# Moving the weights of layer three ahead of layer one's loop, and the last group of layer one into layer two

**Profile.** The page is one execution under the profiler, slowest core; times in us unless marked ns, Lnnn a source line. Parts: engine busy times, 40 slices in busy tenths (PEclk is TensorE's granted clock), DMA queues, the critical chain, the costliest instruction groups (busy, mean ns, idle before and its releaser), DMA issues.

```text
span 1457.2 us, 27811 instructions
## 1 busy us (share of the span) xinstructions
PE 1397.3 (96%) x9561; PEld 1186.5 (81%) x9561; DVE 1075.0 (74%) x2017; ACT 978.5 (67%) x1826; POOL 467.6 (32%) x494
## 2 busy tenths in 40 slices
PE   4999979999999999999999999999998999999997
PEld 2666669888888888888888888888887888888886
DVE  3799999856665766756766667667577898898895
ACT  4888876655665656656566555666557888888885
POOL 2599978700000100100100001001014665665664
PEclk9999989999999999999999999999998999999998
DMA  9100000000000000000000000000000000000000
GB/s 310 39 0 0 0 1 1 1 1 1 0 1 0 0 0 0 0 0 0 0 0 0 0 0 0 0 0 1 1 1 9 23 22 29 22 22 29 22 26 33
DMA packets 23087, 21.63 MB, mean 15 GB/s; under 512 B 3329, under 2 KB 22145, under 8 KB 23041
## 3 DMA queue, kind: packets, MB, share of 16 engines
q1 hardware_dynamic: 23040, 21.05, 4.4%
HBM read 12.66 MB, written 8.39 MB: 14 GB/s over the span
## 4 chain that ended last, share of the span: by engine, by line
PE 62%; issue 15%; POOL 12%; DVE 7%; ACT 2%; POOLq 0%; DVEq 0%; ACTq 0%
PE l_pR L975 18%; PE l_pH L975 18%; PE l_pZ L975 9%; POOL l_logit L1546 7%; PE l_pT L1017 6%; PE l_pT L985 3%; POOL x_stream L1558 2%; DVE l_stats L186 1%; DVE x_stream L832 1%; PE l_pW L320 1%; PE l_pT L1000 1%; POOL rstd L207 1%; PE l_pT L1379 1%; DVE l_yT_lo L822 1%; DVE l_u L588 1%
## 5 line engine op out<-in xcount | busy, mean ns | idle before, releaser
L204 POOL TENSOR_TENSOR l_ve<-l_mv,eps 128x4 f32<-128x4 f32 x32 | 15.9, 497 | 759.6 <-DVE l_mv L196 759.4
L1546 POOL TENSOR_TENSOR l_logit<-l_logit,l_top 128x512 f32<-128x512 f32 x128 | 132.0, 1042 | 68.7 <-DVE l_top L1591 60.9
L1186 DVE TENSOR_TENSOR l_aT_lo<-l_pT,l_aT_hi 128x512 fp32r<-128x512 f32 x94 | 63.6, 690 | 120.7 <-ACT l_aT_hi L1104 120.7
L1586 DVE TENSOR_TENSOR l_logit<-l_pS,mask 128x512 f32<-128x512 f32 x128 | 84.8, 683 | 43.3 <-PE l_pS L1365 43.2
L1194 DVE TENSOR_TENSOR l_d<-l_hv,l_hT 128x1024 f32<-128x1024 f32 x48 | 59.3, 1235 | 74.4 <-ACT l_hv L1114 74.0
L1114 ACT ACTIVATE l_hv<-l_pH,bh 128x512 f32<-128x512 f32 x96 | 66.2, 689 | 68.0 <-PE l_pH L975 68.0
L1120 ACT ACTIVATE l_hT_hi<-l_hT 128x512 fp32r<-128x512 f32 x64 | 39.5, 634 | 103.3 <-DVE l_hT L1202 103.3
L1489 ACT ACTIVATE l_prob<-l_logit 128x512 f32<-128x512 f32 x128 | 80.3, 631 | 29.5 <-POOL l_logit L1546 27.0
L1017 PEld LDWEIGHTS l_pT<-adjT,l_nat 128*128 128x128 f32 x752 | 90.0, 191 | 5.4 <-issue 2.9
L1104 ACT ACTIVATE l_aT_hi<-l_pT 128x512 fp32r<-128x512 f32 x94 | 54.2, 593 | 59.3 <-PE l_pT L1017 59.3
L1017 PE MATMUL l_pT<-adjT,l_nat 128*128 128x128 f32 x752 | 92.0, 275 | 0.0
(11 more groups left out here) (259 smaller groups left out, 4548.3 us busy)
## 6 DMA issues: line engine op xcount, KB each, us to landing
x_stream<-in_x SPq DMA_DIRECT2D x16, 512.0 KB, 8.6
out<-x_stream SPq DMA_DIRECT2D x32, 256.0 KB, 2.1
l_raw_w<-in_L_gnn_w_w SPq DMA_DIRECT2D x3, 512.0 KB, 7.4
l_raw_u<-in_L_gnn_u_w SPq DMA_DIRECT2D x2, 256.0 KB, 8.0
a_bc<-in_L_gnn_a SPq DMA_DIRECT2D x1, 256.0 KB, 4.4
W<-in_L_gnn_W SPq DMA_DIRECT2D x1, 256.0 KB, 4.9
l_L_gnn_Wq<-in_L_gnn_Wq SPq DMA_DIRECT2D x1, 256.0 KB, 7.3
l_L_gnn_Wk<-in_L_gnn_Wk SPq DMA_DIRECT2D x1, 256.0 KB, 6.9
```

Of the source, the lines that this page charges most:

```text
L1186: dve.tensor_tensor(aT[1][:, k, :], pT[k][:], aT[0][:, k, :].bitcast(F32), ALU.subtract).then_inc(a_lo_ready, 1)
L1546: pool.tensor_tensor(logit[:, r], logit[:, r], bcast(top[:, r], N), ALU.subtract).then_inc(shifted, 1)
L1586: dve.tensor_tensor(logit[:, r], pS[r][:].rearrange("p (m n) -> p m n", n=N), bcast_mid(c.mask[:], M), ALU.add).then_inc(masked, 1)
```

**Old kernel.**

| what | value |
|---|---|
| median of 3 runs | 1457.73 us (1453.46 to 1459.32) |
| the profiled execution, its own time | 1458.98 us |
| its span in the trace | 1457.2 us |
| TensorE matmul busy | 1397.3 us (96%) |
| TensorE weight load busy | 1186.5 us (81%) |
| VectorE busy | 1075.0 us (74%) |
| ScalarE busy | 978.5 us (67%) |
| GpSimd busy | 467.6 us (32%) |
| shares of the chain that ended last | TensorE 62%, issue 15%, GpSimd 12%, VectorE 7%, ScalarE 2% |

**Task.**

```python
h = relu(layernorm(x)); x = x + attention_over_adj(h, W, a, beta)        # layer one: softmax, then elu(att @ h + beta * h)
h = relu(layernorm(x)); x = x + (adj @ h) @ weight + bias                # layer two
h = relu(layernorm(x)); x = x + gated(h, w3, w4, w5, u3, u5)             # layer three: three gated steps
h = relu(layernorm(x)); x = x + multi_head(h, Wq, Wk, Wv, Wo)            # layer four: 8 heads, masked by adj
```

**Patch.** The gated weights are loaded ahead of most of x, summed, transposed and split before the loop of layer one, and TensorE waits for the last split in group 0 of the loop. Layer two's own weight (W1) is split in groups 1 and 2. The weights of layer four (Wq, Wk, Wv, Wo) are split in layer two: the rounded parts on ScalarE in its first four groups, the rests on GpSimd in its last four. The engines' loops of layer one, but GpSimd's, end after group 14; the attention, the elu, the residual and the statistics of group 15, and the last steps of group 14, are interleaved with the first groups of layer two. Of the last two groups the clip at zero, and of the last group the scaling by beta, go back to GpSimd. PSUM banks are dealt out anew.

```diff
-def over_groups(eng, body, peel=2):
+def over_groups(eng, body, peel=2, end=G):
 
...
-    for g in range(G - peel, G):
+    for g in range(G - peel, end):
...
-        pT = [bank("pT0"), bank("pT1")]
+        pT = gth.banks
+        pS, pP = bank("pS"), bank("pP")
         pW = [bank("pW0"), bank("pW1")]
-        pS, pP = gth.banks
         pO = [bank("pO0"), bank("pO1")]
-        next_y = [pS, pP]
-        turned = [pT[0], pT[1], pW[0], pW[1], pT[0]]
...
+        def fold_bv(pe):
+
+            pe.wait_ge(straight_landed, 4 * 16)
+            pe.wait_ge(bv_wide_ready, C)
+            pe.wait_ge(hw_ready, G * 2)
+            for k in range(C):
+                last = pe.matmul(pW[0][:, 0:D], bv_wide[:, k, :], wo_raw[:, k, :], start=(k == 0),
+                                 stop=(k == C - 1))
+            last.then_inc(c.bv_out_ready, 1)
...
+        def straight_highs(act, n):
+            act.wait_ge(straight_landed, 4 * 16)
+            _, raw, (hi, _) = straight[1 + n]
+            act.activation(hi[:], raw[:], ACT.Copy).then_inc(c.straight_hi, 1)
+
+        def straight_lows(pool, n):
+            _, raw, (hi, lo) = straight[1 + n]
+            pool.wait_ge(c.straight_hi, n + 1)
+            pool.tensor_tensor(lo[:], raw[:], hi[:].bitcast(F32), ALU.subtract).then_inc(c.straight_lo, 1)
...
+        def out_statistics(dve, g):
+            dve.wait_ge(x_ready, g + 1)
+            norm_statistics(dve, c, norm_out, g)
+            norm_moments(dve, c, norm_out, g)
+
         def sync_program(sp):
+            for k, w in [*u_raw.items(), *reversed(w_raw.items())]:
+                sp.dma_start(w[:], rows_of(t[f'L2_gnn_{k}_w'])).then_inc(gated_landed, 16)
+            for g in range(AHEAD, AHEAD + 4):
                 load_x(sp, t, c, g)
...
-            def turn_weights(some):
-
-                for n in some:
-                    if n < 2:
-                        pe.wait_ge(gated_landed, len(gated) * 16)
-                        pe.wait_ge(hT_ready, G * C)
-                    elif n < 4:
-                        pe.wait_ge(sums_ready, 4)
-                        pe.wait_ge(hw_ready, G * 2)
-                    else:
-                        pe.wait_ge(gated_lo, 1)
+            def turn_weights():
+
+                for n in range(len(gated)):
+                    pe.wait_ge(gated_landed, len(gated) * 16)
+                    if n >= 2:
+                        pe.wait_ge(sums_ready, (1, 2, 4)[n - 2])
+                    if n >= 3:
+                        pe.wait_ge(gated_lo, n - 2)
...
+                if isinstance(g, int) and g == 0:
+                    pe.wait_ge(gated_lo, len(gated))
+                turn_probs(pe, g)
                 if exists(g + 1):
                     scores(g + 1)
                     project(g + 1, 1 - p)
-                if isinstance(g, int) and g >= G - 2:
-                    turn_weights((0, 1) if g == G - 2 else (2, 3))
-                attend(g, p)
+                attend(pe, g, p)
...
-            over_groups(pe, body)
-            turn_weights((4,))
-
-            pe.wait_ge(straight_landed, len(straight) * 16)
-            pe.wait_ge(bv_wide_ready, C)
-            pe.wait_ge(gated_lo, 3)
...
-            pe.wait_ge(gth.h_ready, GB)
-            pe.wait_ge(lrelu_ready, G)
-            pe.wait_ge(probT_ready, G)
...
+            turn_weights()
+            over_groups(pe, body, end=G - 1)
...
+                elif g + 3 - G < 2:
+                    next_norm(g + 3 - G)
...
-                    if isinstance(g, int) and g == G - 2:
-
-                        act.wait_ge(hw_ready, G * 2)
-                        act.activation(bhw[1][:], hw[1][:], ACT.Copy, scale=c.beta[:]
-                                       ).then_inc(last_bhw_ready, 1)
                     probs(g + 1)
...
-                if isinstance(g, int) and g >= G - 4:
-                    split_straight(g - G + 4)
-                if isinstance(g, int) and g == G - 1:
-                    split_straight(4)
-                if isinstance(g, int) and g >= G - 2:
-                    take_weights((0, 1) if g == G - 2 else (2, 3))
+                if isinstance(g, int) and g == 1:
+                    act.wait_ge(w1_landed, 16)
+                    act.activation(c.W1[0][:], w1_raw[:], ACT.Copy).then_inc(w1_hi, 1)
...
+            take_weights()
+            over_groups(act, body, peel=4, end=G - 1)
...
-                if exists(g, G - 2):
-
-                    pool.wait_ge(u_ready, g * GB + GB)
-                    need(pool, ex_ready, g)
-                    settle(pool, c.settled_pool)
-                    pool.tensor_scalar(low[:], u[:], 0.0, None, ALU.min).then_inc(low_ready, 1)
+                pool.wait_ge(u_ready, g * GB + GB)
+                need(pool, ex_ready, g)
+                settle(pool, c.settled_pool)
+                pool.tensor_scalar(low[:], u[:], 0.0, None, ALU.min).then_inc(low_ready, 1)
                 if exists(g + AHEAD):
                     norm_factors(pool, c, norm_in, g + AHEAD)
-                if exists(g + 1, G - 1):
+                if exists(g + 1):
                     scale_hw(g + 1, 1 - p)
-                if isinstance(g, int) and g >= G - 2:
-                    low_straight((0, 1, 2) if g == G - 2 else (3, 4))
-                if not isinstance(g, int) or g > 0:
+                if isinstance(g, int) and g == 2:
+                    pool.wait_ge(w1_hi, 1)
+                    pool.tensor_tensor(c.W1[1][:], w1_raw[:], c.W1[0][:].bitcast(F32), ALU.subtract
...
-                if isinstance(g, int) and g >= G - 2:
-                    clip(g)
...
-                if isinstance(g, int) and g == G - 4:
-                    sum_halves('w3')
-                    sum_halves('w4')
-                elif isinstance(g, int) and g == G - 3:
-                    sum_halves('w5')
-
-                    dve.wait_ge(sums_ready, 2)
-                    dve.tensor_tensor(w_raw['w3'][:, :, 0:D], w_raw['w3'][:, :, 0:D], w_raw['w4'][:, :, 0:D],
-                                      ALU.subtract).then_inc(sums_ready, 1)
-                elif isinstance(g, int) and g >= G - 2:
-                    low_weights((0, 1) if g == G - 2 else (2, 3))
-
...
             leaky_scores(0)
             mask_scores(0)
             maxima(0)
-            over_groups(dve, body, peel=PEEL)
-            elu(G - 1)
-            residual(G - 1)
-            dve.wait_ge(x_ready, G)
-            norm_statistics(dve, c, norm_out, G - 1)
-            norm_moments(dve, c, norm_out, G - 1)
-            low_weights((4,))
-            dve.wait_ge(biases_landed, biases * 16)
-            dve.wait_ge(bv_out_ready, 1)
-            dve.tensor_tensor(c.bias3[:], pW[0][:, 0:D], c.bias3[:], ALU.add).then_inc(bias3_ready, 1)
+            for k in ('w5', 'w4', 'w3'):
+                sum_halves(k)
+            dve.wait_ge(sums_ready, 3)
+            dve.tensor_tensor(w_raw['w3'][:, :, 0:D], w_raw['w3'][:, :, 0:D], w_raw['w4'][:, :, 0:D],
+                              ALU.subtract).then_inc(sums_ready, 1)
+            low_weights()
+            over_groups(dve, body, peel=PEEL, end=G - 1)
...
+                if isinstance(g, int) and g == 2:
+                    behind.elu_exp(act, G - 1)
                 if exists(g + 2):
                     normed(g + 2, p)
                 if exists(g + 1):
                     take_y(g + 1, 1 - p)
-
-            act.wait_ge(behind.x_ready, G)
+                if isinstance(g, int) and g < 4:
+                    behind.straight_highs(act, g)
+
             take_y(0, 0)
+            behind.take_probT(act, G - 1)
+            behind.elu_exp(act, G - 2)
             over_groups(act, body, peel=4)
 
...
                 pool.wait_ge(h_ready, g * GB + GB)
                 xg = c.x[:, bass.ds(g * GB, GB), :]
                 pool.tensor_tensor(xg, xg, bcast_mid(c.bias1[:], GB), ALU.add).then_inc(biased, 1)
+                if isinstance(g, int) and g in (2, 4):
+                    norm_factors(pool, c, behind.norm, G - 3 + g // 2)
+                if isinstance(g, int) and g >= G - 4:
+                    behind.straight_lows(pool, g - G + 4)
                 if not isinstance(g, int) or g > 0:
                     norm_factors(pool, c, norm, g - 1)
 
-            over_groups(pool, body)
+            over_groups(pool, body, peel=6)
...
+                if isinstance(g, int) and g == 0:
+                    pe.wait_ge(behind.hT_ready, G * C)
                 if isinstance(g, int) and g == 1:
-                    pe.wait_ge(behind.gated_lo, 5)
+                    pe.wait_ge(behind.lrelu_ready, G)
+                    pe.wait_ge(behind.probT_ready, G)
...
             def project(g, p):
                 if isinstance(g, int) and g == 0:
-                    pe.wait_ge(behind.straight_lo, 5)
+                    pe.wait_ge(behind.w1_lo, 1)
                     pe.wait_ge(behind.bias3_ready, 1)
+                    pe.wait_ge(behind.hw_ready, G * 2)
+                if isinstance(g, int) and g == 1:
```

(166 more changed lines are left out.)

90 lines of the change are left out of this document (12 added, 78 removed).

**Outcome.** Run time stayed within half a per cent, up by 0.31%.

| kernel | median | ratio to the kernel before (95%) |
|---|---|---|
| before, 9 runs | 1458.49 us (1453.46 to 1459.32) | |
| changed, 9 runs beside it | 1462.43 us (1460.23 to 1464.77) | 1.0031 (1.0020 to 1.0042) |
| changed, unaltered, timed again, 11 runs | 1462.48 us (1460.01 to 1464.53) | 1.0022 (1.0012 to 1.0033) |

The account below looks back on a forecast made before the run. It took VectorE, with GpSimd close behind, to bound layer one and TensorE layer two. A loop 4 to 4.5 us later, a projection some 10 us earlier and slower first groups left 2 to 5 us: 1454 us, between 1446 and 1462.

Parts of the forecast that it names:

- The loop of layer one was to start 4 to 4.5 us later: Start of layer one: transposes ahead of the loop make the whole loop 4 to 4.5 us later, with no slack.
- The wait for a bank to be emptied: Before layer one's loop: two of five transposes must wait for ScalarE and VectorE to empty their banks; no separate size.
- the forecast 36.2: Before layer one's loop: ScalarE begins on the transposes only after group 0, at about 36.2 us.
- the forecast 38.5: Start of layer one: the loop's first matmul at about 38.5 us instead of 34.08.
- Nine VectorE operations of 0.66 us and two clips, about 8 us: End of layer one: this work leaves the crowded stretch, about 8 us, and TensorE no longer idles from 200 to 205.
- The first projection of layer two was to come some 10 us earlier: Hand-over to layer two: its first projection starts some 10 us earlier than at 212.35, even with the later loop.
- Of that lead 2 to 5 us were to be left by the end of the first four groups: Layer two: after its first four groups 2 to 5 us of lead are left, kept by the TensorE-bound rest.
- four groups at 6.7 to 7.1 us instead of 4.6: Layer two's first four groups: some 10 us of VectorE work from layer one's end lengthens each from 4.6 to 6.7-7.1 us.
- GpSimd's clip and bias: Start of layer two: group 15's clip stands ahead of GpSimd's first bias of 2.4 us, so the first residual comes late.
- the forecast 1454: Whole kernel: predicted 1454 us, between 1446 and 1462; faster by over 0.5% with chance 0.24.

**Why the prediction was wrong.**

**The main cause.** The change loses 5.3 us at the start of layer one's loop and wins back only 2.3 us where layer one hands over to layer two. The loss: the five weight transposes now stand ahead of the loop and share three banks of PSUM. TensorE waits 2.21 us for VectorE to empty one, then runs the matmuls of group 1's rows in 3.22 us instead of 1.88. From group 0's row maximum to group 1's first operation VectorE takes 15.6 us, not 10.3, and layer one has nothing that makes this up. With a bank for each transpose that time fell back to 10.59 us, layer three started at 286.67 us instead of 290.98 and 292.91 in two profiles of the change, and the median fell from 1462.48 to 1459.86 us. The win: from the scores of layer one's last group to layer three's first matmul the change takes 102.06 us instead of 104.40. It would have won more: with two orders on GpSimd put right this stretch took 98.29 us, and the median was 1455.99 us. In the profiles a further 2.0 us are lost in the last 15 us, where TensorE's granted clock was lower (see the end of this section).

**The loop of layer one was to start 4 to 4.5 us later: right in size, and on the path.** VectorE's first operation of group 1 came 4.44 us later (of the 5.3 us, 0.9 had been won ahead of it: group 0's row maximum came at 28.37 instead of 29.26). The wait for a bank to be emptied was in the forecast; the rest of the way was another. ScalarE began on the weights at 34.48, earlier than the forecast 36.2, and the loop's first matmul came at 37.39, earlier than the forecast 38.5. But the rows' matmuls, which the forecast left at their old length, took 1.34 us longer at a lower granted clock of TensorE (0.68 and 0.59) behind its wait. So the size came out right in part by luck. The Trainium skill, page "TensorE: Matmul & The Clock Gate", section "What's actually happening", says that the array's clock is gated to one of two levels by how busy the engine has been; the trace agrees in so far as the rows' matmuls took 1.88 us at a granted 1.00 and 3.22 us in the stretch with the low grant.

**Nine VectorE operations of 0.66 us and two clips, about 8 us, were to leave the crowded end of layer one: the work left, the time only in part.** Four of the nine lay ahead of the last group's scores. From the scores of group 13 to those of group 15 VectorE took 20.01 us before (165.02 to 185.03) and 19.81 after (169.11 to 188.92). In the change it stands still for 1.12 and 1.15 us ahead of the scores of the last two groups, until ScalarE's leaky relu is done: there the work had filled time in which VectorE would have waited for ScalarE. The other five and the clips lay behind those scores, and from there to group 15's attention result (`l_u`) VectorE took 12.99 us (188.92 to 201.91) instead of 14.90 (185.03 to 199.93).

**The first projection of layer two was to come some 10 us earlier: right.** It came at 200.94 instead of 212.35, 11.4 us earlier.

**Of that lead 2 to 5 us were to be left by the end of the first four groups, and to be kept by the rest of layer two: this is the step that failed.** It failed in three ways. First, the forecast's own terms don't give it: four groups at 6.7 to 7.1 us instead of 4.6 lose 8.4 to 10 us of a lead of some 10, which leaves 0 to 1.6. Second, at the end of the four groups 0.65 us was left (233.15 against 233.80). The first residual (VectorE's addition of layer two's result to x) stood 3.06 us behind GpSimd's clip and bias, which the forecast had named without a price of its own; doing the bias ahead of the clip brought layer three 1.73 us nearer to the last scores. So the first residual was only 5.5 us early, though the projection was 11.4 us early. The next four groups, in which VectorE was busy for 22.39 of 24.18 us with the last group's work among its own, took 4.8 us more than before (19.3 us); at 6.0 us each they were shorter than the forecast 6.7 to 7.1. Third, the rest of layer two did not keep what was left: in its last group the residual came 1.16 us later than before, as it waited 1.81 us for GpSimd, which does four subtractions of 1.28 us for layer four's weights in the last four groups. The forecast had not priced these at all. With them put behind the loop, the wait was gone and layer three came 2.03 us nearer to the last scores.

**The sum.** With both losses of the hand-over mended, and the late loop left as it is, the kernel took 1455.99 us (0.9979 of the kernel before, 0.9968 to 0.9989). That this is near the forecast 1454 is in part luck: in its profile layer three starts only 0.49 us earlier than before, not 2 to 5, and the rest of the gain lies behind that point (1165.7 us instead of 1167.8). Without the turning and its sums, where layer three computes with zero weights, layer three started at 286.90 us and the kernel took 1454.85 us (0.9970, 0.9959 to 0.9981).

**What stays open.** At layer three's start the changed kernel lags 1.55 us in one profile and 3.48 in another; the medians differ by 3.9 and 3.3 us. From there on the work is the same (but for the zero weights), yet eight profiles took 1165.0 to 1169.6 us for it. Most of this lies in the last 15 us. Up to layer four's third last addition to x, all took 1148.4 to 1149.6 us; from there to the last addition it was 13.15 to 16.77. That last stretch in the kernel before, in the changed kernel, and in the one with the four subtractions behind the loop (stretch, length, busy time of TensorE's matmuls and loads, VectorE, ScalarE, GpSimd, granted clock, DMA share, GB/s):

```profile
1439.02:1453.77 14.75, 8.77 (x76) 7.76 (x76) 5.36 (x11) 6.26 (x12) 4.15 (x4) 0.83 0.11 37
```

```profile
1440.38:1457.13 16.75, 10.78 (x76) 9.53 (x76) 5.36 (x10) 6.26 (x12) 4.14 (x4) 0.68 0.10 32
```

```profile
1438.59:1451.74 13.15, 7.18 (x76) 6.09 (x76) 5.35 (x10) 6.17 (x12) 4.15 (x4) 0.97 0.12 41
```

The same 76 matmuls keep TensorE busy for 7.18 us at a mean granted clock of 0.97, for 8.77 at 0.83 and for 10.78 at 0.68, and the time in which it does nothing is 5.97 or 5.98 us in all three: the whole difference is TensorE's clock. One matmul of the last output projection, before and after:

```profile
1451.65 0.28 PE L1390 MATMUL l_pW<-wo_hi,l_oT_lo 128*128 128x256 f32 x1
```

```profile
1454.55 0.41 PE L1393 MATMUL l_pW<-wo_hi,l_oT_lo 128*128 128x256 f32 x1
```

So 2.0 of the 3.4 us by which the changed kernel's span is longer arise at the end. Both profiles of the changed kernel, and that with a bank for each transpose, are slow there (16.73 to 16.77 us), those with GpSimd's order mended the least (13.15 to 13.85). Whether the time at which layer three begins decides this, or chance, no run tells. Nor do the profiles explain every median: with a bank for each transpose layer three started 2.8 us ahead of the kernel before, and the profiled execution ended 1.1 us ahead, but the median is the same (1459.86 against 1459.19, ratio 1.0009, 0.9998 to 1.0020).

**What to carry to other kernels.**

Work that is moved ahead of a loop is priced by what stands behind it in each engine's order: here the transposes cost the loop 0.3 us with a bank of PSUM each, and 5 us where two of them had to take a bank a second time. Work that is moved off a busy engine buys only what the next engine in the chain leaves: ask which wait would take its place. And at a seam between two stages, count the small operations on the slow engine too, in the order in which they stand: four of 1.28 us cost 2.0 us, and a clip ahead of a bias 1.7 us.

**What the runs showed of the hardware that was not expected.**

A wait of 2.21 us of TensorE was followed by a stretch with a low granted clock (0.59 from 38.00 to 40.60 us in the changed kernel), in which a matmul group took 3.22 us; without the wait the grant was 1.00 in the same place and the group took 1.88 us. The wait and the longer matmuls make 3.6 us together. At the end of the kernel, the same 76 matmuls took 7.18, 8.77 and 10.78 us at mean grants of 0.97, 0.83 and 0.68, and the kernel's end moved by as much.

GpSimd and VectorE stretched each other, but not everywhere. GpSimd's clip of 128x1024 took 2.78 us in one place and 3.75 us in another, where a VectorE operation with two inputs in SBUF (an addition to x, 206.47 to 208.49, in the kernel with the bias ahead of the clip) was already running when it began at 207.38. VectorE's multiplication of the scores by the mask took 0.69 us with GpSimd idle and 2.15 us at 54.54 us beside GpSimd's scaling by beta (54.25, 1.90 us):

```profile
44.68 0.69 DVE L590 TENSOR_TENSOR l_e<-l_e,adj 128x512 f32<-128x512 f32 x1
...
54.25 1.90 POOL L554 TENSOR_TENSOR l_bhw<-l_hw,beta 128x1024 f32<-128x1024 f32 x1
...
54.54 2.15 DVE L590 TENSOR_TENSOR l_e<-l_e,adj 128x512 f32<-128x512 f32 x1
```

The Trainium skill, page "SBUF — State Buffer", section "SBUF: two separate sides", says that these two engines share a pair of ports that one operation holds as a whole, a VectorE operation with two inputs in SBUF against a GpSimd operation that reads SBUF among them. The trace agrees here: GpSimd's scaling ended at 56.15, 1.61 us after the multiplication's start, and the multiplication ended 0.54 us later. It doesn't agree where GpSimd's operation was the clip, which reads one tile: in the changed kernel an addition to x with two inputs in SBUF started at 204.68, inside the clip (203.79 to 206.57), and took 1.23 us, where the same addition with GpSimd idle took 1.21 (at 58.34).
